# Trading the steps of two transposes in a gated cross-attention block

## What was changed

The constants that say in which step of a unit the two transposes stand trade their values: the raw outputs of the unit before are turned in step 3, the maxima of the next unit in step 4. By them `ORDER`, the waits for the banks and ScalarE's copies (steps 5 and 6) trade places too, and one part of the preparation of the feed-forward weights on VectorE (`KT + O_STEP + 2`) stands one step earlier. GpSimd's order and the transfers' order stay.

```
-    MX_STEP, O_STEP, OT_STEP, Y_STEP = 3, 4, 8, 11
+    MX_STEP, O_STEP, OT_STEP, Y_STEP = 4, 3, 8, 11
```

## The program it belongs to

```
q = split_heads(layernorm(x) @ Wq + bq);  k, v = split_heads(ctx @ Wk + bk), split_heads(ctx @ Wv + bv)
scores = q k^T / sqrt(8) + mask                      # 8 x 16 x 256 x 1601
x = x + tanh(g_xattn) * (softmax(scores) @ v @ Wo + bo)
h = gelu(layernorm(x) @ quant(W_fc)^T + b_fc + 2 * (layernorm(x) @ A_fc^T) @ B_fc^T)
x = x + tanh(g_ffn) * (h @ quant(W_proj)^T + b_proj + 2 * (h @ A_proj^T) @ B_proj^T)
```

## Where the time went without the edit

| | before |
|---|---|
| median of 3 runs | 672.95 us (669.76 to 675.84) |
| profiled execution, its own time | 674.26 us |
| its span in the trace | 672.5 us |
| TensorE busy | 624.6 us, 93% |
| VectorE busy | 553.0 us, 82% |
| ScalarE busy | 548.9 us, 82% |
| GpSimd busy | 276.4 us, 41% |
| mean granted TensorE clock | 0.974 of full speed |

### One profiled run, no edit

One profiled execution on the slowest core, in us unless ns is written; L12 is line 12 of the kernel. 1 busy time (PEld: TensorE's weight loads), 2 busy tenths in 40 slices (PEclk: granted clock), 3 DMA queues, 4 the chain that ended last, 5 costly groups with the idle time before them and its releaser, 6 DMA issues.

```text
span 672.5 us, 17024 instructions
## 1 busy us (share of the span) xinstructions
PE 624.6 (93%) x6822; PEld 272.3 (40%) x6822; DVE 553.0 (82%) x652; ACT 548.9 (82%) x1092; POOL 276.4 (41%) x490
## 2 busy tenths in 40 slices
PE   6889797999999999999999999999999999999998
PEld 4566452333333333333333333333333333333487
DVE  7965665999999999999999999999999999974041
ACT  5566455999999999999999999999999999997452
POOL 2023530583438344842574266428442622270100
PEclk9798887999999999999999999999999999999899
DMA  8789996444262325334432534363434242000001
GB/s 297 264 294 286 296 300 234 121 94 104 51 174 51 99 59 166 59 91 112 112 99 51 128 96 100 58 171 64 107 57 126 60 105 52 3 2 2 1 24 41
DMA packets 47354, 77.52 MB, mean 115 GB/s; under 512 B 9871, under 2 KB 32439, under 8 KB 47274
## 3 DMA queue, kind: packets, MB, share of 16 engines
q1 hardware_dynamic: 46332, 76.27, 42.8%
q10 hardware_dynamic: 942, 0.14, 0.1%
HBM read 49.54 MB, written 26.53 MB: 113 GB/s over the span
## 4 chain that ended last, share of the span: by engine, by line
PE 58%; DVE 19%; ACT 8%; SPq 6%; issue 5%; DMA 2%; POOL 0%; DVEq 0%; POOLq 0%; ACTq 0%
PE ps L1305 23%; DVE mx_part L995 16%; PE ps L1287 13%; PE ps L1239 11%; ACT pt L869 7%; PE ps L1345 2%; PE ps L1358 2%; PE ps L1158 1%; PE ps L1264 1%; SPq L432 1%; PE ps L1163 1%; DMA mx_scr<-mx_bf 1%; DVE q_ops L941 1%; SPq L466 1%; DMA work<-in_ctx 1%
## 5 line engine op out<-in xcount | busy, mean ns | idle before, releaser
L995 DVE TENSOR_REDUCE mx_part<-ps 128x2 f32<-128x800 f32 (+1 forms) x512 | 480.8, 987 | 54.1 <-PE ps L1239 43.7
L869 ACT ACTIVATE pt<-ps 128x512 f32<-128x512 f32 (+1 forms) x832 | 451.9, 596 | 55.5 <-PE ps L1287 42.1
L1305 PE MATMUL ps<-pt,v_op 128*32 128x256 f32 (+1 forms) x3328 | 268.4, 394 | 7.8 <-issue 7.8
L1239 PE MATMUL ps<-k_op,q_ops 54*128 54x400 bf16 (+1 forms) x1024 | 172.9, 337 | 5.6 <-DVE mx_part L995 5.6
L1287 PE MATMUL ps<-q_ops,k_op 54*128 54x256 bf16 (+1 forms) x1664 | 164.3, 276 | 8.6 <-DMA q_ops<-mx_scr 2.5
L1305 PEld LDWEIGHTS ps<-pt,v_op 128*32 128x32 f32 (+1 forms) x3328 | 66.6, 108 | 101.9 <-ACT pt L869 51.6
L1287 PEld LDWEIGHTS ps<-q_ops,k_op 54*128 54x128 bf16 (+1 forms) x1664 | 57.0, 96 | 105.4 <-ACT pt L869 81.8
L1239 PEld LDWEIGHTS ps<-k_op,q_ops 54*128 54x128 bf16 x1024 | 48.7, 93 | 118.0 <-issue 57.5
L639 POOL CAST mx_bf<-mx_t 8x128 bf16<-8x128 f32 x32 | 9.0, 283 | 194.2 <-ACT mx_t L835 175.1
L661 POOL TENSOR_TENSOR o_inv<-work,one_neg 128x8 f32<-128x8 f32 x32 | 52.7, 1648 | 19.6 <-ACT work L850 17.1
L1163 PEld LDWEIGHTS ps<-w_qkv,work 128*128 128x128 f32 (+1 forms) x208 | 30.4, 209 | 14.6 <-issue 11.6
(11 more groups left out here) (164 smaller groups left out, 447.1 us busy)
## 6 DMA issues: line engine op xcount, KB each, us to landing
k_scr<-k_pool SPq DMA_DIRECT2D x24, 400.2 KB, 5.3
k_op<-k_scr SPq DMA_DIRECT2D x64, 150.1 KB
k_op<-k_scr SPq DMA_DIRECT2D x64, 100.1 KB
v_scr<-v_op SPq DMA_DIRECT2D x8, 768.0 KB
q_ops<-q_scr SPq DMA_DIRECT2D x128, 48.0 KB
v_in<-v_scr SPq DMA_DIRECT2D x8, 768.0 KB
k_pool<-k_scr SPq DMA_DIRECT2D x7, 800.5 KB, 7.6
work<-in_ctx SPq DMA_DIRECT2D x7, 768.0 KB
```

Source lines behind the costliest of these rows:

```text
L869: act.activation(pt[0:r, slot, hb * BANK:(hb + 1) * BANK], bank(step_bank(g, t, hb))[0:r, :], ACT.Exp).then_inc(exp_done, 1)
L995: nc.vector.tensor_reduce(mx_part[:, g % 2, :, pr, qt, n], ps[:, 2 * (c % 2):2 * (c % 2) + 2, 0:hi - lo], AX.X, ALU.max).then_inc(s1_done, 1)
L1239: m = nc.tensor.matmul(outs[hb], q1_op[half(hb, 0, KR), slot, pr, qt * P:(qt + 1) * P], kv_k[half(hb, 0, KR), slot, pr, lo:hi], start=(arm ...
L1305: m = nc.tensor.matmul(bank(PV_BANK)[32 * h:32 * h + 32, 0:S], v_op[0:r, g, t, h, :], pt[0:r, (KT * g + t) % 4, (h % 2) * BANK + (h // 2) ...
```

## Measured

The edit cost 0.99% of the run time.

| | before | after |
|---|---|---|
| median | 673.13 us (669.76 to 675.84, 6 runs) | 679.27 us (673.99 to 683.9, 6 runs) |
| profiled execution, its own time | 674.26 us | 673.99 us |
| first copy of raw outputs, from the start of the trace | 129.52 us | 127.28 us |
| attention, first to 31st copy of raw outputs | 483.97 us | 488.46 us |
| last unit's, 31st to 32nd copy | 24.87 us | 22.59 us |

The ratio is 1.0099, with a 95% interval from 1.0067 to 1.0131: 6.1 us more in the medians, 4.5 to 8.8 us by the interval. The profiled executions do not show it in their totals, since the one of before lies in the upper half of its runs and the one of after is the fastest of its own. So the two traces are compared stage by stage.

A forecast was written before the change was run, and what follows sets the result against it. The prediction took three almost equally full engines (VectorE, TensorE, ScalarE) to bound the attention, at 15.85 us a unit. Its sum was 672.95 - 1.5 + 2.4 + 1 + 5 = 680 us, between 669 and 691.

The forecast's parts named there:

- The largest term: Second unit of five batches: ScalarE's copy of the turned outputs waits for GpSimd's residual; 5 to 8 us, about 5 counted.
- The delay of the load: Keys' load queued behind the maxima's load, whose copy comes 1.57 us later; residual moves from about 392.5 to 394.
- The normalising: GpSimd normalises outputs 1.57 us later; TensorE waits in step 8 of each batch's first unit, about 0.3 us eight times: 2.4 us.
- The small gain: Step 3: TensorE's 0.23 us wait goes, the product behind starts at most 0.05 us earlier; 1 to 2 us over 31 units.
- The rival that counted all 0.23 us per unit as a gain: Step 3's wait comes back in full in 31 units, 7 us, keys land as before: 667 us; chance of faster 0.10.
- The later maxima: The maxima's load moves from 411.72 to 413.3, before its use at about 416.6: mostly hidden, perhaps 1 us in all.

## Looking back

### Why the forecast of the time held, and which of its steps did not

The forecast was 680 us, between 669 and 691, from a sum of about 7 us: 5 for a wait that the trade creates, 2.4 for outputs normalised late, 1 for the maxima's later load, less 1.5 for a wait that goes. Measured were 679.27 us, 6.1 more than before. That the sum came so near is in part luck: the trace of the changed kernel has 3.9 us for the first term, nothing for the second and third, and a loss of 0.6 us in place of the gain, 4.5 us in all; what the medians have beyond that, no trace shows.

**The main cause** is a wait that the trade created in five of the 32 units, the second unit of five batches (a unit is one batch's group of four heads). There ScalarE copies the turned, that is transposed, outputs into a buffer that holds the projected outputs until GpSimd has added them to x as the residual. That copy moved 1.57 us earlier, and the residual ended later by 0.4 to 2.0 us, because GpSimd casts a later batch's keys ahead of it, these keys are loaded behind the maxima, and the maxima came one step later. The trace shows five waits of ScalarE, 4.9 us in all, passed on to TensorE through the ring of PSUM banks, and these five units are 3.9 us longer. With a buffer that makes the wait unnecessary, and everything else as changed, the kernel took 673.48 us, against 671.92 before and 679.27 for the change as it was (673.13 before beside it).

**The largest term had the right mechanism and was a little too large: 5 to 8 us forecast, about 5 put into the sum, 3.9 us measured in one trace of the changed kernel and 2.9 in the other.** It needed two rows: the copy's place, 1.5 to 2.4 us behind the end of the residual before the change, and the cast that began when its keys landed. The trade eats that margin from both sides. With the trade in the second unit alone, which moves only the copy, the ratio was 1.0001; with it in the first unit alone, which moves only the keys' load, 1.001; with both, 1.0122. Each shift by itself fits into the margin, but for one wait of 0.7 us; the two together do not.

**The delay of the load was taken too evenly.** The forecast put it at 1.57 us in each batch. The load was issued later by 0.79, 1.38, 1.44, 0.00 and 1.58 us, counted from the copy of the raw outputs, and the residual ended later by 1.99, 1.35, 1.55, 0.35 and 1.95. The row that the forecast read, a cast at 390.22 us, is from the fourth of these batches, where the load was issued late before the change too. Nor does the issue settle when a load lands: wherever the trade stood in the first unit and the stores kept their place ahead, in 25 batches of five traces, the load was issued 4.4 us ahead of the copy of the raw outputs, and the cast began between 2.4 and 4.9 us behind that copy. The Trainium skill, "DMA: Bandwidth & Descriptors", section "Queues, rings and completion order", says that each DMA engine consumes the descriptors of a ring in order. The run that issued the keys' load ahead of three stores agrees: the median time from issue to landing fell from 8.4 to 5.6 us for such loads and rose from 5.2 to 6.8 for such stores.

**The normalising was no term: 2.4 us forecast, 0 measured.** The forecast was that in a batch's first unit the transpose of step 8 would wait about 0.3 us for outputs normalised 1.57 us later. The place of that transpose was right, 10.44 us behind the copy of the raw outputs. But the end of the normalising was read in a third unit, 9.00 us behind that copy; in a first unit it stood at 8.85, and it moved by 1.44 us, not 1.57. So the outputs were ready with 0.18 us to spare in all eight batches, where 1.6 us had been left before. (The forecast's own figures, 413.95 less 413.82, give 0.13 us and not 0.3.) GpSimd and TensorE's weight load in one such unit, first before, then after the change:

```profile
379.12 0.30 POOL L664 TENSOR_TENSOR work<-work,o_inv 128x64 f32<-128x64 f32 x1
...
381.01 0.20 PEld L1321 LDWEIGHTS ps<-ident,work 128*128 128x128 f32 x2 [0.18 <-ACT pt L869]
```

```profile
381.05 0.29 POOL L664 TENSOR_TENSOR work<-work,o_inv 128x64 f32<-128x64 f32 x1
...
381.53 0.20 PEld L1321 LDWEIGHTS ps<-ident,work 128*128 128x128 f32 x2 [0.18 <-ACT pt L869]
```

The wait is for the exponentials (L869), 0.18 us before and after. The step that failed is a margin read in a unit of another kind, with a shift carried over in full: together an error of 0.3 us, on a margin of which 0.18 was left.

**The small gain had the wrong sign: 1 to 2 us faster forecast, about 0.6 us slower measured.** TensorE's wait of 0.23 us per unit for VectorE's reduction did go, but the turn that took its place lasts 0.17 us longer and still waits for the same exponentials, so the product behind it starts 4.24 instead of 4.20 us after the copy of the raw outputs, and most of the units are 0.02 to 0.03 us longer. The rival that counted all 0.23 us per unit as a gain (667 us) overlooked that wait.

**The later maxima cost nothing by themselves.** The load of the maxima began 9.6 to 10.8 us after the copy of the raw outputs, and TensorE has no wait for it, before or after, but a single one ahead of the first unit. The 1 us that was put in was not there.

**What stays open.** The waits and the small loss make 4.5 us in one trace of the changed kernel and 3.5 in the other, while the medians differ by 6.1 (4.5 to 8.8). With the wait taken away 0.2 to 0.7% stays, of which the trace of that kernel shows 0.65 us. A part of the rest may be the clock, as in the run with the trade in the first two units of each batch alone, where a unit lost 2.9 us by a wait of 2.0; but neither trace of the changed kernel has this. Of its runs without a trace the mean granted clock is on record beside the time: the two at 0.982 took 676.92 and 677.75 us, and the kernel before took 670.5 to 672.7 at 0.982 in later runs. So a lower mean clock is not the main part of the difference, and whether the waits were longer in those runs is not shown.

That the first trace of the changed kernel is so fast is two stretches outside the attention. Ahead of it, the first copy of raw outputs comes at 127.28 us, where it came at 129.52 before and at 127.2 to 128.7 in the other traces. And its last unit took 22.59 us at full clock, where it is 24.87 before and 24.0 to 24.8 in the other traces. The stretch from 614 to 640 us, first before, then after (window, length, busy us of the five engines, granted clock, share of the transfer engines, GB/s):

```profile
614.00:640.00 26.00, 24.87 (x197) 11.42 (x198) 6.55 (x13) 13.60 (x25) 1.93 (x2) 0.87 0.00 1
```

```profile
614.00:640.00 26.00, 23.62 (x221) 11.50 (x214) 8.60 (x19) 15.40 (x29) 1.93 (x2) 1.00 0.01 1
```

The second trace of the changed kernel has 24.55 us there and its first copy at 128.50, so the change is not what made the first one faster.

### What to carry to other kernels

When two steps trade places, follow both of their products: one consumer comes earlier, and what hangs on the other producer comes later, and where both end at one wait their shifts add up. A wait that no profile shows can have a small margin; read it as the distance from the producer's end to the consumer's start, in the very unit in which they meet. A buffer that two unrelated values share is such a wait, and a second one of 1 KB per partition took it away.

### What the runs showed of the hardware beyond that

Behind a gap of 1.81 us in its work, TensorE's granted clock fell to 0.60 and 0.54 in the next two stretches of 2 us, and eight products took 1.08 us instead of 0.64; behind a gap of 1.63 us in the same trace it fell to 0.50. Behind gaps of 1.23 and 1.17 us in the two traces of the changed kernel it stayed at 1.00 and the products at 0.64 us. The Trainium skill, "TensorE: Matmul & The Clock Gate", section "Part 1: The HAM clock gate", describes two levels of this clock, 1.2 and 2.4 GHz; the stretch at 0.50 agrees with the lower of them. In the two units with the longer gaps, waits of 2.00 and 1.83 us cost 2.93 and 2.79.
